# A mixture of experts in a fixed order of 128-row places, with all gate and up weights on chip

### Which function is being tuned?

```python
xn = _layernorm(x)                          # x: 4 x 512 tokens, 256 wide
s = attn(xn)                                # RWKV: k, v, r projections, a scan over the sequence, then Wo
g = silu(ffn(xn))
return x + s * g

# attn
shifted = pad(xn)[:, :-1]
k, v, r = (xn * m + shifted * (1 - m)) @ W.T # three mixes m, three weights; r through a sigmoid
# scan over the sequence: m_out = max(mx, k + first); out = (e1*num + e2*v) / (e1*den + e2)
#   with e1 = exp(mx - m_out), e2 = exp(k + first - m_out);  then the state is updated with decay
s = (r * rwkv) @ Wo.T

# ffn: 16 experts, each token goes to 4 of them
top_w, top_e = top_k(softmax(xt @ w_router.T), 4);  top_w /= sum(top_w)
for e in range(16):
    h = silu(xt @ w_gate[e]) * (xt @ w_up[e])      # 256 -> 256
    out += coeff[:, None] * (h @ w_down[e])
```

### Which lines change?

Each expert gets four places of 128 rows at fixed positions (`LEVELS` = 4, 512 rows). Units 0 to 15 hold the first two places of expert `i`, in the table's columns `i` and `16 + i`; units 16 to 31 each hold one place of two different experts, in the columns `2i` and `2i + 1`. Rows beyond an expert's 512 go to overflow tiles of 128 rows from unit 32 on, each with its own expert; at least 34 units run, and further pairs run behind branches. The gate and up weights of all 16 experts (8 MB) are loaded once, before the loop, in four transfers; overflow units load theirs (two experts each) over the first ones' places. A token tile's rows come back group by group (two tiles, eight groups, a ring of four) as soon as the fixed order makes them final; sums, SiLU, gate, residual and store of the first groups are put into the loop's steps from 26 on, with a fallback branch that repeats groups if a count of rows is above a bound. The output projection of each group runs in a loop step once its scan piece is done, and ScalarE copies it to `rT`. The scan is written with one exponential fewer (three arrays instead of four, an argument limited to 34.5) and is spread over 26 steps by estimated durations. One PSUM bank, instead of two, holds the down products.

```diff
-NEED = ROWS // UNIT
-FIRST = NEED + 1
+LEVELS = ROWS // (E * P)
+NEED = LEVELS * E // 2
+MORE = 3 * 16
+FIRST = NEED + 2
+NP = NEED + MORE // 2
...
+        wgu = sb("wgu", [P, E, C, 2 * D])
...
+        def columns(i):
+            return (i, E + i) if i < E else (2 * i, 2 * i + 1)
+        def experts(i):
+            return (i, i) if i < E else (2 * i % E, (2 * i + 1) % E)
...
+            for k in range(E // LEVELS - 1):
+                load_weights(k)
+            sp.wait_ge(slots_known, 1)
+            load_weights(E // LEVELS - 1)
...
+            def load_rows(m):
+                q = m % RINGS
+                if m < RINGS:
+                    sp.wait_ge(wkv_ready, C * (q + 1))
+                else:
+                    sp.wait_ge(acc_ready, finished(m - RINGS))
+                for j in range(2):
+                    at_n = (2 * q + j) * D
+                    sp.dma_start(y4[:, :, at_n:at_n + D], y_v[:, 2 * (m % GROUPS) + j]).then_inc(y_in[q], 16)
...
-            def gate_up(i, par, loads):
+            def gate_up(i, par, spaces):
                 pe.wait_ge(xt_ready, i + 1)
-                pe.wait_ge(wgu_loaded[par], loads)
+                pieces = [(spaces[0], 0, UNIT)] if spaces[0] == spaces[1] else [(e, a * P, P) for a, e in enumerate(spaces)]
                 for half, free, done in ((0, sg_ready, gate_psum), (1, h_ready, up_psum)):
                     wait(pe, free, i - 1)
-                    for h in range(C):
-                        at_n = half * D + h * P
-                        ins = product(ps[:, B_G + 2 * par + half, h * UNIT:(h + 1) * UNIT],
-                                      lambda c: wgu[:, par, c, at_n:at_n + P],
-                                      lambda c: xTg[:, par, c, :])
+                    for e, first, n in pieces:
+                        for h in range(C):
+                            at_n = half * D + h * P
+                            ins = product(ps[:, B_G + 2 * par + half, h * UNIT + first:h * UNIT + first + n],
+                                          lambda c: wgu[:, e, c, at_n:at_n + P],
+                                          lambda c: xTg[:, par, c, first:first + n])
                     ins.then_inc(done, 1)
...
+            def project_out(n):
+                pe.wait_ge(wkv_ready, C * (n // 2 + 1))
+                wait(pe, s_ready, n)
+                for j in range(2):
+                    t = 2 * n + j
+                    ins = product(ps[:, B_R, j * D:(j + 1) * D], lambda c: rT[:, c, t * P:(t + 1) * P],
+                                  lambda c: woT[:, c, :])
+                ins.then_inc(s_psum, 1)
...
+        WKV_STEPS = 26
+        S_AT = {WKV_DONE[2 * (n // 2) + 1] + 3 + n % 2: n for n in range(GROUPS)}
+        SUMMED_AT = {26 + m: (m,) for m in range(5)}
+        GATED_AT = {28 + m: (m,) for m in range(4)}
...
             for i in range(FIRST - 2):
-                step(i)
+                hidden(i, i % 2)
+                for piece, part in WKV_AT.get(i, ()):
+                    wkv(piece // C, piece % C, part)
+                for m in GATED_AT.get(i, ()):
+                    gated(m)
+                for m in SUMMED_AT.get(i, ()):
+                    summed(m)
...
+            last_tile(0)
+            last_tile(1)
+            last_gated(0)
+            last_gated(1)
```

More of the change, by code:

```diff
@@ L134, in rwkv_times_moe @@
         gt, eq, pre, pos, lg = (scratch(T, E) for _ in range(5))
-        ntile, base_row, ones16 = (scratch(E) for _ in range(3))
+        spill, spill_at, ones16, code = (scratch(E) for _ in range(4))
         ntilei = scratch(E).bitcast(i32)
@@ L222, in rwkv_times_moe, with finished, uses, ring_uses @@
         dve_step, pool_step = sem("dve_step"), sem("pool_step")
[L223 to L229, removed]
+        y_in = [sem(f"y_in{i}") for i in range(RINGS)]
+        y_last_in = [sem(f"y_last_in{i}") for i in range(2)]
+        xre_in = [sem(f"xre_in{i}") for i in range(RINGS)]
+        out_stored = [sem(f"out_stored{i}") for i in range(RINGS)]
+        acc_ready, silu_ready, s_psum, s_ready, res_ready = (
+            sem("acc_ready"), sem("silu_ready"), sem("s_psum"), sem("s_ready"), sem("res_ready"))
+        ffn_times_s = sem("ffn_times_s")
+        AGAIN = range(GROUPS, 2 * GROUPS - 1)
+        def finished(m):
+            return m + (1 if m < GROUPS - 1 else 2)
+        def uses(m):
+            return 1 + m // RINGS
+        def ring_uses(m):
+            return sum(2 if i == GROUPS - 1 else 1 for i in range(m % RINGS, m + 1, RINGS))
+        def tiles_of(m):
+            g = m % GROUPS
+            return slice(2 * g, 2 * g + 2)
+        def columns(i):
+            return (i, E + i) if i < E else (2 * i, 2 * i + 1)
+        def experts(i):
+            return (i, i) if i < E else (2 * i % E, (2 * i + 1) % E)
         def wait(eng, s, value):
@@ L250, in optional @@
             level(0)
+        ARGS = ("max", "keep", "new", "out")
+        USES = ("num", "den", "sum")
+        ENDS = ("rec0", "rec1", "end")
+        US = {"max": 1.3, "keep": 0.75, "new": 0.75, "out": 1.2, "num": 2.0, "den": 1.95, "sum": 1.4, "rec0": 1.75, "rec1": 1.75, "end": 1.4}
+        PIECES = BATCH * C
+        WKV_STEPS = 26
+        WKV_AT, EXP_AT, WKV_DONE = {}, {1: 0}, {}
+        order = [(n, part) for p in range(PIECES)
+                 for n, parts in ((p, USES), (p + 1, ARGS), (p, ENDS)) if n < PIECES for part in parts]
+        spent, whole = 0.0, sum(US[part] for _, part in order)
+        for n, part in order:
+            i = int(spent / whole * WKV_STEPS)
+            WKV_AT.setdefault(i, []).append((n, part))
+            spent += US[part]
+            if part == "out":
+                EXP_AT[i + 2] = n
+            if part == "end":
+                WKV_DONE[n] = i
+        for n in range(1, PIECES):
+            made = [i for i, parts in WKV_AT.items() if (n, "out") in parts]
+            read = [i for i, parts in WKV_AT.items() if (n, "num") in parts]
+            assert made[0] < read[0]
+        assert len(EXP_AT) == PIECES
+        S_AT = {WKV_DONE[2 * (n // 2) + 1] + 3 + n % 2: n for n in range(GROUPS)}
+        SUMMED_AT = {26 + m: (m,) for m in range(5)}
+        GATED_AT = {28 + m: (m,) for m in range(4)}
+        SILU_AT = {29 + m: m for m in range(5)}
+        assert len(S_AT) == GROUPS and max(S_AT) < FIRST
         block = ctx.enter_context(nc.Block())
@@ new lines, in _ @@
+            sp.wait_ge(proj_out, BATCH * 3 * C)
+            for m in range(RINGS):
+                load_x(m)
+            rows_ready(32 * (E // 2))
+            for m in range(3):
+                load_rows(m)
+            rows_ready(32 * (E * 3 // 4))
+            load_rows(3)
+            load_rows(4)
+            store(0)
+            load_x(4)
+            rows_ready(32 * (NEED // 2))
+            load_rows(5)
+            store(1)
+            load_x(5)
+            load_rows(6)
+            for m in (2, 3):
+                store(m)
+                load_x(m + RINGS)
@@ L291, in _ @@
+            store(4)
+            last = GROUPS - 1
+            q = last % RINGS
+            sp.wait_ge(acc_ready, finished(last - RINGS))
             sp.wait_ge(last_y_psum, 2 * 2)
             for par in range(2):
[L293 to L301, removed]
@@ L302, in _ @@
-            sp.wait_ge(out_stored, 16 * (T // 2))
+                sp.wait_ge(y_out[par], scattered)
+            for j in range(2):
+                at_n = (2 * q + j) * D
+                sp.dma_start(y4[:, :, at_n:at_n + D], y_v[:, 2 * last + j]).then_inc(y_last_in[j], 16)
+            for m in (5, 6):
+                store(m)
+            for j in range(2):
+                sp.wait_ge(res_ready, last + j + 1)
+                sp.dma_start(out_v[:, 2 * last + j, :], acc[:, q, j * D:(j + 1) * D]).then_inc(out_stored[q], 16)
@@ L304, in _ @@
+            for m in range(RINGS, GROUPS):
+                sp.wait_ge(out_stored[m % RINGS], 16 * ring_uses(m))
+            with sp.If(once_more > 0):
+                for m in AGAIN:
+                    load_rows(m)
+                    load_x(m)
+                    store(m)
+                for m in AGAIN[-RINGS:]:
+                    sp.wait_ge(out_stored[m % RINGS], 16 * ring_uses(m))
         @block.gpsimd
@@ L379, in step @@
                 if i >= LAG:
-                    scatter(i - LAG, (i - LAG) % 2, dst_idx, 2 * (i - LAG))
+                    scatter(i - LAG, (i - LAG) % 2, dst_idx, columns(i - LAG))
             for i in range(FIRST):
@@ L412, in _, with load_experts @@
                 act.dma_start(wT[w], src.rearrange("(c p) n -> p c n", p=P)).then_inc(proj_in, 16)
[L414 to L418, removed]
+            def load_experts(i):
+                act.wait_ge(up_psum, NEED - E // 2 + 2 if i < FIRST else i - 1)
+                for a in range(2):
+                    n = 2 * (i - NEED) + a
+                    expert = act.value_load(more_expert[0:1, n:n + 1], min_val=0, max_val=E - 1)
```

(122 more changed lines are left out.)

378 lines of the change are left out of this document (177 added, 201 removed).

### What does the profiler show before the change?

The page is one execution under the profiler, slowest core; times in us unless marked ns, Lnnn a source line. Parts: engine busy times, 40 slices in busy tenths (PEclk is TensorE's granted clock), DMA queues, the critical chain, the costliest instruction groups (busy, mean ns, idle before and its releaser), DMA issues.

```text
span 335.4 us, 4743 instructions
## 1 busy us (share of the span) xinstructions
PE 298.1 (89%) x1413; PEld 234.0 (70%) x1414; DVE 253.4 (76%) x522; ACT 146.2 (44%) x220; POOL 214.8 (64%) x214
## 2 busy tenths in 40 slices
PE   0798999797999999999999999999999899979900
PEld 0434444344888888888888888888888688858800
DVE  2979899949779599597795995977959501567796
ACT  1891864224562734635528246355282232311131
POOL 3600299957767777778777777787777772444150
PEclk9999999999999999999999999999999999999975
DMA  7894000032565647655556566666465759949634
GB/s 236 277 409 209 1 0 1 2 125 88 155 204 166 208 147 221 220 185 162 183 170 238 167 205 167 209 199 217 133 215 158 215 195 334 311 181 311 221 127 155
DMA packets 31771, 61.46 MB, mean 183 GB/s; under 512 B 4668, under 2 KB 22077, under 8 KB 31616
## 3 DMA queue, kind: packets, MB, share of 16 engines
q10 hardware_dynamic: 6848, 21.26, 19.7%
q1 hardware_dynamic: 17408, 21.24, 18.6%
q0 software_dynamic: 7488, 18.63, 17.6%
HBM read 48.52 MB, written 14.42 MB: 188 GB/s over the span
## 4 chain that ended last, share of the span: by engine, by line
PE 64%; DVE 13%; POOL 10%; DMA 7%; issue 4%; ACT 1%; ACTq 1%; DVEq 0%; SPq 0%; POOLq 0%
PE ps L541 57%; POOL ohB L344 8%; PE ps L646 4%; DVE arena L983 2%; DMA rows<-wgu_in 2%; PE ps L551 2%; DMA wrou<-wrouT_in 1%; DMA rows<-y_rows 1%; DVE arena L1014 1%; DMA y_rows<-arena,e_idx 1%; POOL arena L362 1%; POOL y_rows L398 1%; DMA arena<-xn_rows,tok_idx 1%; DVE arena L761 1%; DVE rows L736 1%
## 5 line engine op out<-in xcount | busy, mean ns | idle before, releaser
L541 PE MATMUL ps<-arena,rows 128*128 128x256 f32 x624 | 141.3, 380 | 2.3 <-issue 2.3
L541 PEld LDWEIGHTS ps<-arena,rows 128*128 128x128 f32 x624 | 115.4, 190 | 17.0 <-issue 3.0
L362 POOL DMA_INDIRECT arena<-xn_rows,tok_idx x78 | 83.2, 1067 | 27.6 <-issue 21.0
L369 POOL DMA_INDIRECT y_rows<-arena,dst_idx x66 | 73.0, 1106 | 22.5 <-issue 19.2
L541 PE MATMUL ps<-wdn,arena 128*128 x312 | 73.8, 380 | 1.7 <-DVE arena L917 1.6
L917 DVE TENSOR_TENSOR arena<-arena,ps 128x512 f32<-128x512 f32 x39 | 26.3, 677 | 54.8 <-ACT arena L498 31.1
L541 PEld LDWEIGHTS ps<-wdn,arena 128*128 128x128 f32 x312 | 59.0, 190 | 10.7 <-issue 2.8
L503 ACT COPY arena<-ps 128x512 f32<-128x512 f32 x37 | 21.6, 585 | 78.0 <-PE ps L541 78.0
L344 POOL TENSOR_SCALAR ohB<-late 128x128 f16<-128x128 f32 x24 | 30.7, 1290 | 24.4 <-DVE late L822 24.4
L541 PE MATMUL ps<-arena 128*128 128x512 f32 x96 | 45.5, 606 | 0.4 <-DVE arena L761 0.4
L498 ACT ACTIVATE arena<-ps 128x512 f32<-128x512 f32 x39 | 23.5, 603 | 25.8 <-PE ps L541 25.6
(11 more groups left out here) (142 smaller groups left out, 318.5 us busy)
## 6 DMA issues: line engine op xcount, KB each, us to landing
rows<-wgu_in ACTq DMA_DIRECT2D x39, 512.0 KB, 3.6
wdn<-wd_in SPq DMA_DIRECT2D x1, 4096.0 KB, 14.0
rows<-y_rows SPq DMA_DIRECT2D x2, 2048.0 KB, 12.0
rT<-x_in SPq DMA_DIRECT2D x4, 512.0 KB, 6.1
xn_rows<-rT SPq DMA_DIRECT2D x4, 512.0 KB, 3.6
kT<-x_in SPq DMA_DIRECT2D x8, 256.0 KB, 4.8
rows<-y_rows SPq DMA_DIRECT2D x4, 512.0 KB, 6.1
rows<-y_rows SPq DMA_DIRECT2D x8, 256.0 KB, 5.0
```

Source lines behind the costliest of these rows:

```text
L362: pool.indirect_dma_start(out=xg[i % XG][:, j, :], out_offset=None, in_=xn_rows, in_offset=bass.IndirectOffsetOnAxis(ap=tok_idx[:, 2 * i + ...
L369: pool.indirect_dma_start(out=y_rows, in_=ysb[:, par, j, :], in_offset=None, out_offset=bass.IndirectOffsetOnAxis(ap=idx[:, n + j:n + j + ...
L541: ins = nc.tensor.matmul(dst, lhsT(c), rhs(c), start=(c == 0), stop=(c == C - 1))
```

### What were the times without the change?

| | us |
|---|---|
| median of 3 runs (337.15 to 339.69) | 337.54 |
| span of the profiled execution | 335.4 |
| TensorE busy with matmuls | 298.1 (89%) |
| VectorE busy | 253.4 (76%) |
| ScalarE busy | 146.2 (44%) |
| GpSimd busy | 214.8 (64%) |
| DMA, mean rate | 61.46 MB at 183 GB/s |

### Did it help?

New time over old: 1.0108, so slower.

Over 15 runs each the kernel after took 341.46 us in the median (340.39 to 345.21) and the kernel before 338.42 us (336.42 to 340.29). The ratio is 1.0108 with a 95% interval of 1.0077 to 1.014: about 1% slower. The prediction was 330 us, range 322 to 342, and faster.

A forecast was written before the change was run, and what follows sets the result against it. The prediction took TensorE, running without gaps from about 85 to 303 us, to set the time. Its sum was 337.5 - 16.9 + 14.0 + 1.5 - 8.5 + 2.5 = 330.1 us, predicted as 330 us, range 322 to 342.

The forecast's parts named there:

- Three units fewer: Matmul loop: 36 units run instead of 39, each costing TensorE 5.62 us, so 16.9 us less.
- The output projections in the loop: Matmul loop: 64 output products, before under the scatter and reload, move into the gapless loop, adding 14.0 us.
- Narrow products: Last 20 units: each 256-column gate or up product becomes two of 128 columns at 110 ns, about 1.5 us more.
- The strongest case against the forecast: Mixed units: f32 weight loads can't overlap, 52 us more over 20 units, about 382 us; chance of slower 0.19.
- The tail: After the last units' copy: VectorE's last sum and gating cover two tiles instead of 16, 8.5 us less.
- Waits and placing: Allowance of 2.5 us for waits caused by VectorE's packed scan and added sums, and for its longer placing.

### Why was the prediction wrong?

The main cause of the 1% loss is time in which TensorE stands still or runs at the lower clock, at two places: the start of the loop ends 10.4 us later than before, and ahead of the last unit TensorE is idle for 10.3 us where it was idle for 2.3, with 1.6 us more in the products behind that. Together these are 20.0 us. Against them the change wins 0.7 us in the loop (three units fewer, less what the projections and narrow products put in), 12.4 us behind it, and 2.3 us of small pauses that are gone. The prediction took it that TensorE runs without gaps from 85 us on, and had 2.5 us in its sum for all such time. That the measured time still lies inside the range of 322 to 342 us is in part luck: 3.9 us of the tail and the 2.3 us of pauses were not forecast.

- **Three units fewer, 16.9 us.** Right. 36 units ran, and a plain one costs 5.62 us as before.
- **The output projections in the loop, +14.0 us.** Right: eight times 1.73 us, 13.8 us. With three of the eight put behind the loop the kernel took 336.2 us, 2.2% less than the changed kernel.
- **Narrow products, +1.5 us.** Nearly right. A mixed unit takes 0.12 us more, 2.4 us for 20 of them. Thirty-two products of 128 columns take 3.57 us, 112 ns each, while the profile has 190 ns for each of their weight loads, so the loads do overlap. The strongest case against the forecast, 52 us from loads that can't overlap, did not come; with units 16 to 31 taken as units of one expert again (half of their rows multiplied by another expert's weights) the kernel took 0.6% less, with intervals that overlap. The Trainium skill, page "TensorE: Matmul & The Clock Gate", section "LDWEIGHTS (loading the stationary operand)", prices a load in ns by its columns over 1.2, which makes an estimate of 107 ns for 128 columns. The spacing of 112 ns in the trace fits that; the 190 ns that the profile has for one load is more.
- **The tail, -8.5 us.** Right in kind, too small: from the first copy of the last down products to the end the time fell from 32.4 to 20.1 us, by 12.4 us. The sums came out near their price: only the last two tiles' are left, in 5.4 us where 15.5 us stood. The larger part of the error is the scatter and reload, which I had left as they were: 11.4 us from that copy to the first of the last sums, for 14.3.
- **Waits and placing, +2.5 us.** This is the step that failed. It was meant for waits that VectorE's denser scan causes and for a longer placing (the building of the table of rows). In the trace TensorE waits for no result of VectorE in the loop. The placing alone took 3.2 us more. And nothing was put down for a slower first gather and the lower clock behind it (7.2 us), nor for the seam ahead of the last unit (8.0 us of idle time and 1.6 us of slower products), though the trace before already had 2.3 us of idle time at that seam, ended by no wait, in the row of the gate and up products.

**The end of the loop.** The prediction followed the products of TensorE and not what its sequencer (which fetches instructions, branches and reads registers) has to do between them. The changed kernel reads six numbers from memory into registers between the branches and the last unit's products, because that unit's experts are only known at run time; the kernel before reads none there and does its reads behind the products. From the first read to the products is 5.3 us in the trace. And the first read begins 5.0 us after TensorE has run dry, with the code of ten optional pairs of units that aren't run between it and the branches (eleven are compiled and one runs; before, it was seven and three). With the reads moved behind the products the idle time fell from 10.3 to 6.4 us, and the ratio to the kernel before from 1.0108 to 0.9999. With one optional pair compiled instead of eleven, and the reads in place, it fell to 3.6 us, and the first read began 2.0 us before TensorE ran dry instead of 5.0 us after. With the reads moved, one optional pair, and transfers, projections and scan moved too, no idle time that ends without a wait was left; TensorE then waited there 1.5 us for weights and 2.9 us for VectorE. That the second part depends on how much code is skipped is shown; that it is the fetch of instructions is only argued, from two instruction transfers between 305 and 307 us, whose engine the trace doesn't give. The late weights of the last unit, which looked like a cause, had all landed by 304 us in the changed kernel.

**The start of the loop.** The transfer of the last 2 MB of gate and up weights is issued at 79.9 us and four loads of x at 82.5 us, among the first gathers. The gather of the second unit took 7.0 us, and 2.7 us in the kernel before. With the weights alone behind the first four units TensorE was still idle for 3.9 us, and the clock fell still; with both transfers there it was idle for 2.5 us, and the clock stayed full. Another 3.2 us came from the placing. Its loop starts 1.3 us later, behind longer arithmetic, and its table is wider: VectorE's eight comparisons have 896 instead of 752 columns and take 1.07 to 1.17 us instead of 0.92 to 1.02. With the table narrowed for 8 overflow tiles the first gather started 1.5 us earlier.

But the start is worth less than it shows: with both transfers moved the first products ended 6 us earlier and the kernel took 340.6 us, since TensorE then waited 3.8 us for VectorE. With VectorE's scan one step later too it took 338.9 us. VectorE was hidden behind the late gather. The same scan step moved without the transfers gave 344.2 us, 0.6% more: VectorE then stood idle 8.7 us ahead of its first hidden values instead of 5.2, and TensorE waited 1.5 us for it behind them.

What the changed kernel could have been: with reads, transfers, three projections and the scan moved, and room for 8 overflow tiles instead of 48, it took 323.1 us, 4.5% less than the kernel before (interval 3.8% to 5.3%). The room for 48 costs: with the same four moved and all of it kept, the kernel took 331.2 us.

### What carries over to other kernels?

Where an engine is busy without a gap, price not only its instructions but what its sequencer does at the seams: six register reads and a jump over unused code cost 10.3 us here, more than a whole unit of products (5.6 us). An idle stretch that ends without a wait in the profile of before is a sign of such a seam. Read registers under products that are still running, and keep code for rare cases short. When a change moves a bulk transfer to the start of a loop, look for the small transfer that the first step waits for, and then for the engine that is second in line, because that one sets what the repair is worth.

### What did the runs show of the hardware?

- TensorE sat idle for 5.05 us ahead of the second unit's transposes and then ran 16 products of 256 columns in 5.89 us instead of 3.46; the granted clock from 86 to 96 us was 0.56, close to 1.2 GHz of 2.4. With 2.5 us of idle time at the same place, both transfers moved, the clock was 1.00 and the products took about 3.5 us. The windows show it (us, busy of TensorE, weight loads, VectorE, ScalarE, GpSimd, clock, DMA share, GB/s), the kernel after and then the one with both moved:

```profile
86.00:96.00 10.00, 7.04 (x23) 5.89 (x24) 4.75 (x8) 5.23 (x5) 6.44 (x7) 0.56 0.84 286
```

```profile
86.00:96.00 10.00, 8.16 (x42) 6.95 (x42) 6.44 (x13) 6.21 (x7) 7.87 (x8) 1.00 0.34 100
```

  The Trainium skill describes this in "TensorE: Matmul & The Clock Gate", section "HAM oscillation — how this bites in real kernels": a wait for a transfer can bring the slow clock, and the next work starts cold. The trace agrees, 5.89 for 3.46 us.
- The engine's loss from an idle stretch is so more than the stretch: here 5.0 us of waiting cost 2.9 us more behind it.
- A read of one value into a register of TensorE's sequencer took about 0.30 us in three of the six cases ahead of the last unit and 0.50 to 0.54 us in the other three. The DMA engines were fully busy during both kinds, so that doesn't tell them apart. The six, with the checks between them, took 5.3 us up to the products.
- TensorE's sequencer came to its first read 5.0 us after the engine had run dry with ten unused pairs of units in the code between, and 2.0 us before it with none.
